# Group norm's root and reciprocal on a packed tile of 64 columns, spread back by a product

## The edit

The variance product writes only one row for each head and chunk: a 128 by 32 block matrix (16 heads, 16 columns of zeros) takes the squares of chunk c to partitions 32c to 32c+31, by 64 columns, in four products. Root and reciprocal then work on 128 by 64. VectorE multiplies the reciprocal, repeated four times, by a mask that keeps in column block c only the partitions of chunk c; one product with a 0/1 matrix spreads this 128 by 256 copy over the features, into the PSUM region that held the variances. The product with the retention reads it from there. The masks of the scores are split in two halves around `delta_out`, and both stand ahead of `normed`; `states` moves ahead of `rotate`.

```diff
-    c["heads"] = np.where(hf[:, None] == hf[None, :], 1.0 / DH, 0.0)
+    c["heads"] = np.where(hf[:, None] == np.arange(32)[None, :], 1.0 / DH, 0.0)
+    c["spread"] = (part % 32)[:, None] == hf[None, :]
+    c["chunk"] = (part // 32)[:, None] == np.arange(4)[None, :]
...
-                    eng.wait_ge(sem("gn_rstd"), n)
-                eng.activation(stdv[:], BST[:, 0:2 * P], ACT.Sqrt, bias=T("eps")).then_inc(sem("gn_std"), 1)
+                    eng.wait_ge(sem("gn_inverse"), n)
+                eng.activation(stdv[:], BST[:, 0:CH], ACT.Sqrt, bias=T("eps")).then_inc(sem("gn_std"), 1)
...
             def rsqrt(n):
                 eng.wait_ge(sem("gn_std"), n + 1)
+                eng.reciprocal(rstd[:], stdv[:]).then_inc(sem("gn_inverse"), 1)
+                eng.wait_ge(sem("gn_inverse"), n + 1)
                 if due(n):
-                    eng.wait_ge(sem("rn_kept"), n)
-                eng.reciprocal(rstd[:], stdv[:]).then_inc(sem("gn_rstd"), 1)
+                    eng.wait_ge(sem("rstd_spread"), n)
+                eng.tensor_tensor(rblk[:], rstd[:].rearrange("p (o t) -> p o t", o=1).broadcast_to([P, 4, CH]),
+                                  T("chunk").rearrange("p (c o) -> p c o", o=1).broadcast_to([P, 4, CH]), ALU.mult).then_inc(sem("gn_rstd"), 1)
             def normed(n, par):
-                eng.wait_ge(sem("gn_rstd"), n + 1)
+                eng.wait_ge(sem("rstd_spread"), n + 1)
...
-                eng.tensor_tensor(rnT[:], rsb[:, par], rstd[:], ALU.mult).then_inc(sem("rn_kept"), 1)
+                eng.tensor_tensor(rnT[:], rsb[:, par], BST[:, 0:2 * P], ALU.mult).then_inc(sem("rn_kept"), 1)
-            def masked(n, par):
+            def masked(n, par, half):
...
-                for g in range(4):
+                for g in range(2 * half, 2 * half + 2):
...
                 if rolled or n >= 0:
                     rsqrt(n)
+                if rolled or 0 <= n + 2 < NPAIR:
+                    masked(n + 2, q % 2, 0)
                 if rolled or 0 <= n + 3 < NPAIR:
                     delta_out(n + 3, (q + 3) % QPS)
+                if rolled or 0 <= n + 2 < NPAIR:
+                    masked(n + 2, q % 2, 1)
                 if rolled or n >= 0:
                     normed(n, q % 2)
-                if rolled or 0 <= n + 2 < NPAIR:
-                    masked(n + 2, q % 2)
+                if rolled or 0 <= n + 3 < NPAIR:
+                    states(n + 3, (q + 3) % QPS)
                 if rolled or n + 4 < NPAIR:
                     rotate(n + 4, q)
-                if rolled or 0 <= n + 3 < NPAIR:
-                    states(n + 3, (q + 3) % QPS)
...
-                mm(BST[:, 0:256], T("heads"), sqr[:], start=True, stop=True).then_inc(sem("variances"), 1)
+                for c in range(4):
+                    ins = mm(BST[32 * c:32 * c + 32, 0:CH], T("heads"), sqr[:, c * CH:(c + 1) * CH], start=True, stop=True)
+                ins.then_inc(sem("variances"), 1)
+            def spread_rstd(n):
+                eng.wait_ge(sem("gn_rstd"), n + 1)
+                mm(BST[:, 0:256], T("spread"), rblk[:].rearrange("p c t -> p (c t)"), start=True, stop=True).then_inc(sem("rstd_spread"), 1)
...
                     delta(n + 3, 1 - p, 1)
+                if last:
+                    spread_rstd(n)
                 if back:
                     within(n + 1, 1 - p)
...
             layer1(0, 0)
+            spread_rstd(NPAIR - 1)
             layer1(0, 1)
```

More of the change, by code:

```diff
@@ L81, in constants @@
     c["gidx"] = np.broadcast_to(np.concatenate([np.arange(NFULL), np.arange(NHALF)]), (P, NET))
-    late = ("cos", "sin", "cdecs", "kept", "hmask", "causal", "heads")
+    late = ("cos", "sin", "cdecs", "kept", "hmask", "causal", "heads", "spread", "chunk")
     c = {n: c[n] for n in sorted(c, key=lambda n: n in late)}
@@ L209, in moe_retention @@
         sg = sb("sg", [P, 2, 32, 5])
-        rsb = sb("rsb", [P, 2, 2 * P]); sqr = sb("sqr", [P, 2 * P]); stdv = sb("stdv", [P, 2 * P]); rstd = sb("rstd", [P, 2 * P])
+        rsb = sb("rsb", [P, 2, 2 * P]); sqr = sb("sqr", [P, 2 * P]); stdv = sb("stdv", [P, CH]); rstd = sb("rstd", [P, CH]); rblk = sb("rblk", [P, 4, CH])
         rnT = sb("rnT", [P, 2 * P])
```

## The program it belongs to

```python
def group_norm(R, gamma, beta, nheads):
    b, s, d = R.shape
    dh = d // nheads                       # 128 // 16 = 8
    Rg = R.reshape(b, s, nheads, dh)
    mu = jnp.mean(Rg, axis=-1, keepdims=True)
    var = jnp.var(Rg, axis=-1, keepdims=True)
    Rn = (Rg - mu) * jax.lax.rsqrt(var + EPS)
    ...
QKD = QK * D[None]
R = jnp.einsum('bhij,bjhd->bihd', QKD, V)
R = R.reshape(b, s, d)
R = group_norm(R, gamma, beta, h)
y = R @ WO
```

## The kernel as it stood

| | |
|---|---|
| time, median of 3 (range) | 616.56 us (616.0 to 617.07) |
| profiled execution, its span | 618.95 us, 617.1 us |
| PE busy | 513.4 us, 83% |
| DVE (VectorE) busy | 427.2 us, 69% |
| ACT (ScalarE) busy | 338.1 us, 55% |
| reciprocal L767 | 32 instructions, 55.4 us, 1730 ns each |
| masks L783 | 128 instructions, 78.9 us, 674 ns each |
| mean granted clock of TensorE | 0.937 |

### Profiler output for the unedited kernel

How to read it: one execution, slowest core, us unless ns; L and a number is a source line. 1 busy time by engine, 2 the same in 40 slices (tenths; PEclk the granted TensorE clock), 3 DMA queues, 4 the chain that set the end, 5 groups by cost and what they waited for, 6 DMA issues and landing times.

```text
span 617.1 us, 23955 instructions
## 1 busy us (share of the span) xinstructions
PE 513.4 (83%) x8787; PEld 449.4 (73%) x8787; DVE 427.2 (69%) x1217; ACT 338.1 (55%) x932; POOL 332.9 (54%) x372
## 2 busy tenths in 40 slices
PE   4867998799999999988899999999999998885000
PEld 3755766577777777766799999999999998784000
DVE  6958789699999999999444444444444457553676
ACT  5753766467777777766455444445554455454221
POOL 7730078777777777750146666566666556433000
PEclk9995899889999999999899999999999999998555
DMA  8860003932222222223167777777777768883996
GB/s 237 266 89 18 12 20 119 248 114 79 70 71 70 70 81 72 71 78 135 59 226 254 252 250 244 246 257 257 255 250 255 249 228 288 291 293 120 309 291 210
DMA packets 85563, 108.02 MB, mean 175 GB/s; under 512 B 13430, under 2 KB 67969, under 8 KB 85392
## 3 DMA queue, kind: packets, MB, share of 16 engines
q1 hardware_dynamic: 72784, 86.41, 44.5%
q0 software_dynamic: 8416, 17.13, 8.5%
q10 hardware_dynamic: 4320, 3.93, 2.0%
HBM read 33.61 MB, written 23.32 MB: 92 GB/s over the span
## 4 chain that ended last, share of the span: by engine, by line
PE 50%; DVE 27%; issue 11%; DMA 6%; SPq 3%; ACT 2%; DVEq 1%; POOL 0%; ACTq 0%; POOLq 0%
PE bank L1174 19%; PE bank L1183 18%; DVE xall L783 9%; DMA work<-y_d 4%; DVE rstd L767 4%; DVE t L758 3%; DVE t L754 2%; PE bank L1164 2%; DVE sg L748 2%; PE bank L1043 1%; PE bank L995 1%; DVE bst L693 1%; PE bank L977 1%; PE bank L1059 1%; SPq L297 1%
## 5 line engine op out<-in xcount | busy, mean ns | idle before, releaser
L467 POOL DMA_INDIRECT y_d<-work,yi x135 | 131.8, 976 | 142.9 <-DVE work L906 112.5
L445 POOL DMA_INDIRECT xs_d<-work,posu x128 | 124.8, 975 | 39.4 <-issue 38.7
L1174 PE MATMUL bank<-work 128*128 128x256 f32 (+1 forms) x632 | 133.6, 355 | 8.1 <-issue 7.1
L1183 PE MATMUL bank<-work 128*128 128x128 f32 x1080 | 133.6, 275 | 0.4 <-DVE work L900 0.4
L1183 PEld LDWEIGHTS bank<-work 128*128 128x128 f32 x1080 | 126.8, 192 | 0.6 <-DVE work L900 0.6
L1174 PEld LDWEIGHTS bank<-work 128*128 128x128 f32 x632 | 104.7, 192 | 19.7 <-issue 8.9
L900 DVE TENSOR_TENSOR work<-bank,work 128x256 f32<-128x256 f32 (+1 forms) x79 | 30.5, 386 | 123.9 <-PE bank L1183 122.4
L640 ACT ACTIVATE work<-bank,work 128x256 f32<-128x256 f32 (+1 forms) x316 | 113.9, 450 | 0.1
L633 ACT ACTIVATE work<-bank 128x256 f32<-128x256 f32 (+1 forms) x79 | 27.8, 353 | 128.7 <-PE bank L1164 128.7
L783 DVE TENSOR_TENSOR xall<-bank,tab 128x512 f32<-128x512 f32 x128 | 78.9, 674 | 0.0
L517 ACT ACTIVATE qz<-bank,tab 128x256 f32<-128x256 f32 x128 | 50.2, 475 | 27.9 <-PE bank L1030 27.9
(11 more groups left out here) (149 smaller groups left out, 774.4 us busy)
## 6 DMA issues: line engine op xcount, KB each, us to landing
work<-stagef SPq DMA_DIRECT2D x79, 578.0 KB, 3.6
work<-y_d SPq DMA_DIRECT2D x16, 512.0 KB, 5.3
work<-xs_d SPq DMA_DIRECT2D x56, 133.0 KB, 3.0
xall<-in_x SPq DMA_DIRECT2D x17, 256.0 KB, 4.0
out<-work SPq DMA_DIRECT2D x16, 256.0 KB, 3.3
xin<-s_all ACTq DMA_DIRECT2D x30, 128.0 KB
xall<-in_x SPq DMA_DIRECT2D x12, 320.0 KB, 4.1
tab<-tables SPq DMA_DIRECT2D x1, 2242.0 KB, 11.1
```

Source lines behind the costliest of these rows:

```text
L445: eng.indirect_dma_start(xs_d, bass.IndirectOffsetOnAxis(ap=posu[:, t, k:k + 1], axis=0), xn[:, t, :], None).then_inc(sem(f"rows_sent{j % ...
L467: eng.indirect_dma_start(y_d, bass.IndirectOffsetOnAxis(ap=yi[:, b, s:s + 1], axis=0), yb[:, b, s, :], None, bounds_check=TOPK * TOK - 1, ...
L1174: mm(BS[c][:, par * ET:par * ET + rows], wb[:, b, c * P:(c + 1) * P], xT[:, par, 0:rows], start=True, stop=True).then_inc(sem("layer1"), 1)
L1183: ins = mm(bank[:, s * DM:(s + 1) * DM], hT[:, par, c, s * P:(s + 1) * P], wb[:, b, W1W + c * DM:W1W + (c + 1) * DM], start=(c == 0), stop ...
```

## Expected

VectorE paced the slots at 7.0 us; after the change TensorE would bound them at 6.75 + 0.25 = 7.0 us. Steady slots 0, front 0 and end 1.5 us more gave 618.0 us, range 614.3 to 620.8.

## Measured

Run time went up by 1.5%.

| | before | changed |
|---|---|---|
| time, median (range) | 616.57 us (616.0 to 617.07) | 626.05 us (623.07 to 628.41) |
| ratio, 95% interval | | 1.0152 (1.0106 to 1.0198) |
| profiled execution, its span | 618.95 us, 617.1 us | 626.79 us, 625.0 us |
| reciprocal L767 | 1730 ns | 550 ns |
| mean granted clock of TensorE | 0.937 | 0.945 |

The change made the kernel slower by 9.5 us. The page of the changed kernel: busy time by engine, and the shares by engine of the chain that ended last.

A forecast was written before the change was run, and what follows sets the result against it.

The forecast's parts named there:

- The sign: Whole kernel: slower than before, 618.0 us forecast; slower by over 0.2% was given chance 0.44.
- the move of the limit from VectorE to TensorE: Retention slots: VectorE falls to 6.25 us a slot while TensorE needs 7.0 us, so TensorE becomes the bound.
- the steady slots gain and lose nothing: The 21 steady slots: TensorE at 7.0 us a slot leaves no gain, give or take 0.1 us each, 2 us in all.
- the end of the slots loses 1.5 us: Last slots, where nothing hides VectorE's new order: later output product and later within and cross products, 1.5 us more.
- VectorE's relief: VectorE in each slot: shorter reciprocal less masked copy and a wait, net 0.75 us off, to 6.25 us.
- TensorE's own slot before: TensorE before the change: 6.92 us a slot less some 0.17 us waiting for the rotation, so 6.75 us.
- TensorE's extra: TensorE in each slot: narrow variance products about 0.25 us, spreading product 0.60 us, net 0.25 us more.
- 1.1 and 0.4 forecast: Slot 29: masks delay the output product about 1.1 us; slot 30: spread and reciprocal wait make it about 0.4 us later.
- The front: First slots: two slots paced by VectorE win about what TensorE loses, so 0 us.
- The strongest other way: TensorE in 21 slots: narrow products and spread cost nothing extra, slot falls 0.2 us, giving 613.8 us; faster had chance 0.26.

## Afterwards

### Why the prediction was wrong

The prediction was 618.0 us with a range to 620.8; the kernel took 626.05 us. The sign was right, and so was the move of the limit from VectorE to TensorE; the size was not. Two steps failed: that the steady slots gain and lose nothing (they lost 3.4 us), and that the end of the slots loses 1.5 us (it lost 5.0 us).

The main cause of the measured outcome: TensorE had almost no room in the slots, so VectorE's relief could give back next to nothing, and the change pays for it with TensorE's time. Between 150 and 260 us TensorE was busy for 106.5 us and waited 3.4 us for ScalarE's copy in the changed kernel, 109.9 of 110 us. The kernel before with nothing added but four narrow products a slot on TensorE shows the same 109.9 us; it took 623.56 us, 7.8 us above the kernel before in the same comparison (ratio 1.0148, 1.0095 to 1.0202), where the whole change costs 9.5 us. And with VectorE relieved by more than the change does (root and reciprocal on 64 columns, no masked copy, no spread), at no cost to TensorE, the slot fell only from 7.06 to 6.79 us and the kernel to 611.22 us. What the slots do not explain is the end of the slots, where TensorE, by all that the traces show, waited for code and then ran at its lower clock: 3.5 us.

- VectorE's relief, put at 0.75 us a slot, to 6.25 us. The reciprocal fell from 1.73 to 0.55 us and the masked copy took 0.42 us, 0.76 us net of those two, but VectorE's busy time fell only from 13.94 to 12.96 us for two slots, to 6.48 us a slot: 0.5 us of relief, as the copy of the state took 234 ns in place of 133 and the masks 683 in place of 674. The forecast was too high by 0.2 us, without effect, since VectorE then waits for TensorE, as forecast.
- TensorE's own slot before, put at 6.75 us. Right: with VectorE relieved it measured 6.79 us. The 6.92 us that it was taken from is only every second slot; the others took 7.08 us, the mean is 7.06.
- TensorE's extra, put at 0.25 us. Right: 0.60 us for the wide variance became 0.24 us, and the spread added 0.62 us; the undisturbed slot of the changed kernel is 7.02 us against a forecast of 7.0.
- The step that failed in the steady slots: that they gain or lose nothing, since every slot would be the undisturbed one. Over 20 slots the undisturbed slot would have given 0.7 us back; but the mean measured 7.22 us, because mostly the first slot of each turn of TensorE's loop (two slots a turn) is 0.2 to 0.4 us longer, and that costs 4.1 us, net 3.4 us lost. The kernel before has uneven slots as well, but there the scores take 1.30 to 1.41 us to the next group, against 1.14 us with VectorE relieved, so part of it can hide in TensorE's wait for the rotated tile. With a single product of 64 columns in place of the four narrow ones the mean was 7.13 us and the slots were even; the excess goes with the number or kind of the narrow products, its mechanism is open, and kernels with the same program for TensorE differ by 0.1 us in the mean (7.19 to 7.30).
- The step that failed at the end of the slots, put at 1.5 us more: it measured 5.0 us more (16.8 to 21.8). 3.5 us of it is a term that the prediction did not have: a hole of 2.38 us in the middle of a group of TensorE's products, which ends 1.26 us behind the end of a packet of code, and the 1.2 GHz level behind it (scores in 2.01 us instead of 1.21). With the first expert loads held back neither came, and the end took 18.3 us. That kernel was not faster as a whole (628.39 us), so this account of the end stands on profiled executions only.
- The 1.5 us themselves fit in size but only in part by the way that was forecast, so luck has a share. In that kernel with the loads held back slot 29 lost 0.94 us and slot 30 lost 0.65 us (1.1 and 0.4 forecast). The forecast had the output product of slot 29 wait for VectorE's masks. It did not wait for VectorE; TensorE spent the time on the spread (0.63 us), on a wait of 0.34 us for its input and on a hole of 0.73 us, where the kernel before had one of 0.51. In slot 30 it waited 1.53 us for the spread's input, where the kernel before waits 1.11 us for the normed tile.
- The front, put at nothing: the variance of pair 8 started 1.3 us earlier. That is within the scatter of this stretch, which was 5 us between kernels with the same program for TensorE (136.9 to 141.8 us).
- The strongest other way, narrow products and spread for free on TensorE, did not come: a spread of a quarter of the columns alone took 0.20 us off the slot, so its full width is paid.

Of the 9.5 us between the medians, the profiled executions locate 7.9 us, and 2.0 us of those lie in the expert stage, where kernels with the same program differ by as much. How the medians divide beyond that is not settled. The four products alone cost 7.8 us by the medians, but only 3.3 us between the two profiled executions.

The new order of VectorE was no part of the loss in the changed kernel that the runs could resolve: with the old order put back it took 623.37 us, 7.19 us a slot. Alone in the kernel before, with the long reciprocal, the same order took 629.94 us, since it puts all four masks inside the ring of work from output product to output product, 7.39 us long with a reciprocal of 1.75 us.

### What to carry to other kernels

An engine that is busy 99.5% of a stretch may have a neighbour at 95%: before work is moved from the first to the second, take the second's undisturbed slot from stretches where it doesn't wait (here 6.75 of 7.0 us) and compare the relief with what is left (0.25 us). That difference caps the gain, and the price is paid in full. Then count the products that the second engine gets: here five took the place of one, and the slots came out 0.2 us longer in the mean than the undisturbed one. And look behind the loop too, where a load of code can fall in the open: here it cost, with the lower clock behind it, as much as the steady slots did.

### What the runs showed of the hardware

- A loop body of TensorE that was doubled, from two to four slots, made the kernel 63 us slower than the changed kernel: 73 packets of code in place of 25, and two holes of 2.3 to 3.4 us at each turn.
- In eight kernels a hole in TensorE's work near the end of the slots, 0.47 to 2.38 us long and inside a group of products that nothing divides, ended 1.3 to 1.5 us behind the end of a packet of code.
- After a hole of 2.38 us on TensorE the granted clock was at its 1.2 GHz level for the next slot (the scores 2.01 us instead of 1.21, the spread 1.22 instead of 0.70). The Trainium skill (TensorE: Matmul & The Clock Gate, Part 1) names two levels, 1.2 and 2.4 GHz. The two durations grew by 1.66 and 1.74, so by less than the clock fell. The hole is not the measure of it: with one of 0.47 us and a wait of 1.03 us behind it the level fell as well, and with holes and waits of 0.73 and 1.53 us it did not.
- Four products of 64 columns into four separate groups of 32 partitions took 0.24 us from their start to the next group's; the wide product of 256 columns took 0.60.
- A reciprocal on VectorE took 1.73 us for 256 columns and 0.55 us for 64; an estimate from the two is 6.1 ns a column and 0.16 us besides. A product of two tiles of 256 columns took 0.42 us.
